# A guard moved from GpSimd to VectorE in a four-layer graph kernel, and the engines' orders set anew

## What was changed

`norm_power` on GpSimd loses its first instruction, the maximum with the smallest square; VectorE has it as a stage of its own. Beside that, the lists of four engines are put in another order. No other instruction is added or removed. The diff, cut to the guard and to the moves from the first norm on that bear on the middle and the late part:

```diff
             def norm_power(g, half):
                 n, at = half_of(half, g), of_half(half)
-                pool.wait_ge(ev["ssu_ready"], n)
-                Q.tensor_scalar(T[g][:, 14, at], T[g][:, 16, at], MIN_NORM ** 2, None, ALU.max).then_inc(ev["nu_sq"], 1)
                 pool.wait_ge(ev["nu_sq"], n)
                 Q.tensor_tensor(T[g][:, 17:19, at], ..., ALU.pow).then_inc(ev["nu_ready"], 1)
...
+            def norm_guard(g, half):                                  # VectorE
+                at = of_half(half)
+                dve.wait_ge(ev["ssu_ready"], half_of(half, g))
+                V.tensor_scalar(T[g][:, 14, at], T[g][:, 16, at], MIN_NORM ** 2, None, ALU.max).then_inc(ev["nu_sq"], 1)
...
@@ GpSimd
             batch_norms()
             gate_biases()
+            own_loops(0)
             rest_of_gate_weights()
             masked_weights(1, 2)
-            own_loops(0)
-            own_loops(1)
             plain_weights()
             masked_weights(1, 3)
             kept_state(0)
             rstd(0, 0, 0)
+            own_loops(1)
             rstd(0, 0, 1)
...
             norm_power(0, 0)
+            degree_power(0, 0)
             norm_power(0, 1)
-            degree_power(0, 0)
...
@@ ScalarE
             deviation_and_rstd(1, 0, 4)
             support_norms(0, 0)
+            artanh_log(1, 0, 4)
             support_norms(0, 1)
-            artanh_log(1, 0, 4)
             sigmoid_and_tanh_tables()
...
@@ VectorE
+            first_norm_stats(0, 0)
+            rest_of_messages(1)
+            norm_moments(0, 0, 0)
             conv_residual(1)
-            rest_of_messages(1)
-            first_norm_stats(0, 0)
-            norm_moments(0, 0, 0)
-            rest_of_conv(1)
             first_norm(0, 0)
             first_norm_stats(0, 1)
+            rest_of_conv(1)
...
             norm_moments(1, 0, 0)
+            attention_degree(1)
+            second_norm_shift(0, 0)
             tangent_factor(0, 0, 2)
-            attention_degree(1)
+            attention_scale(1, 0)
             tangent_series(0, 0, 2)
+            attention_scale(1, 1)
+            first_residual(0, 1)
+            first_residual_stats(0, 1)
             tangent_scale(0, 0, 2)
-            attention_scale(1, 0)
-            first_residual(0, 1)
-            second_norm_shift(0, 0)
-            attention_scale(1, 1)
-            first_residual_stats(0, 1)
             norm_moments(1, 0, 1)
             tangent(0, 0)
+            first_residual(1, 0)
             tangent_factor(0, 2, 4)
+            first_residual_stats(1, 0)
             tangent_series(0, 2, 4)
             tangent_scale(0, 2, 4)
-            first_residual(1, 0)
+            first_residual(1, 1)
+            norm_moments(1, 1, 0)
+            first_residual_stats(1, 1)
             tangent(0, 1)
-            first_residual(1, 1)
-            first_residual_stats(1, 0)
-            first_residual_stats(1, 1)
-            norm_moments(1, 1, 0)
             norm_moments(1, 1, 1)
-            second_norm_shift(0, 1)
             tangent_factor(1, 0, 4)
+            norm_guard(0, 0)
             tangent_series(1, 0, 4)
             tangent_scale(1, 0, 4)
...
@@ TensorE
+            kept_warm(2)
             attended(0, 0, 0)
             attended(0, 0, 1)
-            attended(0, 1, 0)
             attention_degree(1, 0)
             attention_degree(1, 1)
-            kept_warm(2)
+            attended(0, 1, 0)
             attended(0, 1, 1)
-            kept_warm(2)
-            kept_warm(2)
             attended(1, 0, 0)
             attended(1, 0, 1)
+            kept_warm(2)
             attended(1, 1, 0)
             attended(1, 1, 1)
+            kept_warm(2)
+            supports(0, 0, 0)
             supports(0, 1, 0)
-            supports(0, 0, 0)
...
```

More of the change, by code:

```diff
@@ L639, in _ @@
             leading_sum_weights(0)
+            squares(0)
             leading_sum_weights(1)
@@ L642, in _ @@
             leading_even_weights()
-            squares(0)
+            messages(0)
             parts(0)
-            messages(0)
             squares(1)
@@ L653, in _ @@
             exps(1, 0)
+            exps(1, 1)
             leading_gate_weights()
-            exps(1, 1)
             exps(1, 2)
             exps(1, 3)
+            sigmoid_and_tanh_tables()
             summed_messages(0)
-            sigmoid_and_tanh_tables()
             convolved(0)
+            reset_gate(0)
             update_gate(0)
             kept_gate(0)
-            reset_gate(0)
             new_state(0, 0)
@@ L667, in _ @@
             convolved(1)
+            reset_gate(1)
             update_gate(1)
             kept_gate(1)
-            reset_gate(1)
             first_norm_by_features(0, 0)
@@ L682, in _ @@
             first_norm_by_features(1, 1)
+            sigmoids(0, 3)
+            keys(1, 0)
             linear(0)
-            sigmoids(0, 3)
             queries(1)
-            keys(1, 0)
+            linear(1)
             keys(1, 1)
@@ L689, in _ @@
             sigmoids(1, 1)
+            sigmoids(1, 2)
             scaled_attention(0, 0)
-            sigmoids(1, 2)
+            sigmoids(1, 3)
             scaled_attention(0, 1)
-            sigmoids(1, 3)
-            linear(1)
             exp_and_log_tables()
             deviation_and_rstd(0, 0, 2)
-            artanh_log(0, 0, 2)
             scaled_attention(1, 0)
             scaled_attention(1, 1)
+            artanh_log(0, 0, 2)
+            second_norm(0, 0)
             deviation_and_rstd(0, 2, 4)
-            second_norm(0, 0)
             artanh_log(0, 2, 4)
@@ L704, in _ @@
             support_norms(0, 0)
+            artanh_log(1, 0, 4)
             support_norms(0, 1)
-            artanh_log(1, 0, 4)
             sigmoid_and_tanh_tables()
             support_tanh(0, 0)
+            second_norm(0, 1)
             support_tanh(0, 1)
-            second_norm(0, 1)
             support_norms(1, 0)
             second_norm(1, 0)
-            second_norm(1, 1)
             support_tanh(1, 0)
             support_norms(1, 1)
+            second_norm(1, 1)
             support_tanh(1, 1)
@@ L1059, in _ @@
                 V.memset(X1T[g][96:P, :], 1.0)
+            first_weights()
             rest_of_x(0, 0)
-            first_weights()
             rest_of_x(0, 1)
@@ L1076, in _ @@
             rest_of_h1(0)
+            rest_of_h1(1)
             stacked(0)
-            rest_of_h1(1)
+            stacked(1)
             odd_difference()
-            stacked(1)
+            leading_odd_weights()
+            conv_part(0)
+            rest_of_odd_weights()
             masked_weights(0, 0)
             masked_weights(0, 1)
-            leading_odd_weights()
             masked_weights(0, 2)
-            rest_of_odd_weights()
             masked_weights(0, 3)
-            conv_part(0)
             conv_part(1)
             rest_of_messages(0)
+            conv_residual(0)
             masked_weights(1, 0)
+            rest_of_conv(0)
             masked_weights(1, 1)
-            conv_residual(0)
-            rest_of_conv(0)
             reset(0)
@@ L1124, in _ @@
             attention_degree(0)
+            masked_attention(1, 1)
             attention_scale(0, 0)
-            masked_attention(1, 1)
             attention_scale(0, 1)
@@ L1159, in _ @@
             tangent(1, 0)
+            second_norm_shift(0, 1)
+            tangent(1, 1)
+            norm_guard(0, 1)
+            second_residual(0, 0)
             degree_guard(0, 1)
-            tangent(1, 1)
-            second_residual(0, 0)
             second_residual_stats(0, 0)
@@ L1166, in _ @@
             second_residual(0, 1)
-            second_norm_shift(1, 1)
-            degree_mask(0)
+            norm_guard(1, 0)
+            degree_guard(1, 0)
             second_residual_stats(0, 1)
@@ L1171, in _ @@
             norm_moments(2, 0, 1)
-            degree_guard(1, 0)
+            second_norm_shift(1, 1)
             second_residual(1, 0)
-            degree_guard(1, 1)
+            norm_guard(1, 1)
             scaled_norm(0, 1)
             second_residual_stats(1, 0)
+            degree_guard(1, 1)
             third_norm_shift(0, 0)
@@ L1179, in _ @@
             second_residual(1, 1)
+            degree_mask(0)
             second_residual_stats(1, 1)
-            third_norm_shift(0, 1)
             norm_moments(2, 1, 1)
             scaled_norm(1, 0)
+            third_norm_shift(0, 1)
             scaled_norm(1, 1)
+            degree_mask(1)
             last_residual(0, 0)
             last_norm_stats(0, 0, 2)
-            third_norm_shift(1, 0)
             last_residual(0, 1)
             last_norm_moments(0, 0, 2)
+            third_norm_shift(1, 0)
             last_norm_stats(0, 2, 4)
@@ L1192, in _ @@
             third_norm_shift(1, 1)
-            degree_mask(1)
             output(0, 0, 2)
@@ L1478, in _ @@
             kept_warm(6)
+            messages(0, 0)
             kept_warm(2, K[1])
```

(51 more changed lines are left out.)

## What the kernel has to compute

```python
x = _layernorm(x + _L0(x, adj, ...))   # 17-tap convolution, exp(-distance) messages, GRU gates
x = _layernorm(x + _L1(x, adj, ...))   # sigmoid attention, normalized by degrees d ** -0.5
x = _layernorm(x + _L2(x, adj))        # hyperbolic: below
x = _layernorm(x + _L3(x, adj, mask))  # relu(D^-1/2 (A+I) D^-1/2 (x W^T + b))
# _L2
n = max(norm(x), 1e-15);  x_tangent = artanh(min(n, 1 - 1e-7)) * x / n
u = adj @ x_tangent                    # the supports
m = max(norm(u), 1e-15);  y = project(tanh(m) * u / m)
# _L3
deg = (adj + eye).sum(-1);  dis = (deg + 1e-8) ** -0.5
```

## The kernel as it stood

| | |
|---|---|
| median of 3 runs | 107.03 us (106.09 to 108.32) |
| the profiled execution's own time, and its span | 107.26 us, 104.3 us |
| PE (TensorE matmuls) busy | 95.5 us, 92% |
| DVE (VectorE) busy | 75.3 us, 72% |
| ACT (ScalarE) busy | 59.0 us, 57% |
| POOL (GpSimd) busy | 43.5 us, 42% |
| chain that ended last | PE 67%, DVE 15%, ACT 5%, DMA 5% |

### Profiler output for the unedited kernel

The page is one execution under the profiler, slowest core; times in us unless marked ns, Lnnn a source line. Parts: engine busy times, 40 slices in busy tenths (PEclk is TensorE's granted clock), DMA queues, the critical chain, the costliest instruction groups (busy, mean ns, idle before and its releaser), DMA issues.

```text
span 104.3 us, 1869 instructions; the slowest of 8 cores (103.0 to 104.3 us)
## 1 busy us (share of the span) xinstructions
PE 95.5 (92%) x568; PEld 76.7 (74%) x568; DVE 75.3 (72%) x268; ACT 59.0 (57%) x137; POOL 43.5 (42%) x80
## 2 busy tenths in 40 slices
PE   4879999999999999999979999999999989999810
PEld 3568899987689976678844546479799969889700
DVE  3235999989529620697688972577989699899991
ACT  4119879578342315443855764496480587559830
POOL 7610000001999703104522475465500298991551
PEclk9999999999999999999999999999999999999998
DMA  2599999700000000000000000000000000000033
GB/s 76 133 260 298 294 323 341 224 9 0 0 0 9 0 0 0 0 0 0 0 3 0 0 3 6 0 0 0 0 0 3 6 0 0 0 0 0 5 98 101
DMA packets 3757, 5.72 MB, mean 55 GB/s; under 512 B 290, under 2 KB 1828, under 8 KB 3748
## 3 DMA queue, kind: packets, MB, share of 16 engines
q1 hardware_dynamic: 3748, 5.61, 17.9%
HBM read 5.09 MB, written 0.52 MB: 54 GB/s over the span
## 4 chain that ended last, share of the span: by engine, by line
PE 67%; DVE 15%; ACT 5%; DMA 5%; issue 2%; POOL 1%; SPq 1%; POOLq 1%; ACTq 0%; DVEq 0%
PE PS_CONV L1233 12%; PE PS_D L1227 11%; PE PS_D L1328 7%; PE PS_K L1233 6%; DMA X_IN<-in_xT 5%; PE PS_K L1227 3%; PE PS_K L1424 3%; DVE A L904 2%; DVE LATE L924 2%; PE PS_CONV L1251 2%; PE PS_K L1402 2%; PE PS_D L1296 2%; PE PS_K L1462 2%; PE PS_D L1251 2%; PE PS_D L1244 2%
## 5 line engine op out<-in xcount | busy, mean ns | idle before, releaser
L388 POOL TENSOR_TENSOR WL<-LATE,WH 128x1152 fp32r<-128x1152 f32 x1 | 3.2, 3246 | 19.8 <-ACT WH L503 19.8
L1233 PE MATMUL PS_CONV<-H1H,WH 128*128 128x256 f32 x36 | 11.5, 319 | 0.0
L399 POOL TENSOR_TENSOR SD<-MV,POW 128x2 f32<-128x2 f32 x8 | 6.0, 757 | 11.6 <-DVE MV L799 11.5
L1233 PE MATMUL PS_CONV<-H1L,WH 128*128 128x256 f32 x36 | 10.2, 282 | 0.0
L1233 PE MATMUL PS_CONV<-H1H,WL 128*128 128x256 f32 x36 | 10.1, 282 | 0.0
L904 DVE TENSOR_TENSOR A<-A,ADJ 128x512 f32<-128x512 f32 x8 | 7.1, 892 | 3.7 <-ACT A L583 3.7
L1240 PE MATMUL PS_D<-ONER 128*128 128x512 f32 x22 | 7.6, 478 | 1.4 <-POOL ONER L331 1.4
L1328 PE MATMUL PS_D<-A,MSG 128*128 128x512 f32 x16 | 7.8, 592 | 0.0
L1233 PEld LDWEIGHTS PS_CONV<-H1H,WH 128*128 128x128 f32 x36 | 6.8, 189 | 1.3 <-issue 0.7
L1233 PEld LDWEIGHTS PS_CONV<-H1L,WH 128*128 128x128 f32 x36 | 6.8, 188 | 0.8 <-issue 0.7
L1233 PEld LDWEIGHTS PS_CONV<-H1H,WL 128*128 128x128 f32 x36 | 6.8, 189 | 0.0
(11 more groups left out here) (247 smaller groups left out, 308.3 us busy)
## 6 DMA issues: line engine op xcount, KB each, us to landing
ADJ<-in_adjT SPq DMA_DIRECT2D x2, 1024.0 KB, 12.4
LATE<-in_even SPq DMA_DIRECT2D x1, 576.0 KB, 7.3
LATE<-in_gates SPq DMA_DIRECT2D x1, 576.0 KB, 11.9
LATE<-in_odd SPq DMA_DIRECT2D x2, 256.0 KB, 5.7
out<-OUT SPq DMA_DIRECT2D x3, 128.0 KB, 1.8
X_IN<-in_xT SPq DMA_DIRECT2D x2, 128.0 KB, 3.8
X_IN<-in_xT SPq DMA_DIRECT2D x1, 256.0 KB, 5.8
WF<-in_plain SPq DMA_DIRECT2D x1, 256.0 KB, 12.5
```

Source lines behind the costliest of these rows:

```text
L388: Q.tensor_tensor(WL[:, S_IH:S_ALL], W_GATES, WH[:, S_IH:S_ALL].bitcast(F32), ALU.subtract).then_inc(rest_gates, 1)
L399: Q.tensor_tensor(SD[g][:, layer, 1, of_half(half)], MV[g][:, layer, 2, of_half(half)], POW[:, 1, 0:2], ALU.pow).then_inc(ev[f"ln{layer}_r ...
L1233: last = mm(out, w[:, at_col + k * P:at_col + (k + 1) * P], h[:, k:k + PH], start=(k == 0 and i == 0), stop=(k == count - 1 and i == 2))
```

## Measured

Change in run time: +1.5%.

Side by side with the kernel before, the changed kernel took 107.97 us (median of 4 runs, 107.82 to 109.41) against 107.61 us (median of 4, 106.09 to 108.32). The ratio is 1.0152, with a 95% interval of 1.0092 to 1.0213: slower by 1.0 to 2.3 us. The ratio leaves out executions in a slower state, such as those of 108.19 and 108.32 us of the kernel before, and so isn't the ratio of the two medians. The prediction had been 0.9 us faster.

A forecast was written before the change was run, and what follows sets the result against it. TensorE was to bound up to about 53 us and 85 to 98 us, VectorE's small instructions 65 to 85 us. Gains of 0.5, 0.2 and 0.3 us less 0.1 us gave -0.9 us: 106.1 us, between 104.8 and 107.3 us.

The forecast's parts named there:

- TensorE bounds the start and the end, VectorE's small instructions the middle: Whole kernel: TensorE back to back to about 53 us, VectorE's chain paces 65 to 85, TensorE full 85 to 98.
- Four instructions of 0.08 us are added to VectorE; most of this is off the path: Guards moved to VectorE: 1.3 us off GpSimd, about 0.08 us each on VectorE, mostly off the path after 85 us.
- The hole of 0.60 us ahead of the first tangent factor is filled by the second graph's degrees, and the attended sums start earlier, which wins 0.5 us: VectorE ahead of the first tangent factor: degrees fill the idle time, scales let attended sums start earlier, about 0.5 us won.
- The second hole of 0.68 us stays: VectorE ahead of the last tangent factor: its 0.68 us of idle time remains.
- The logarithm ahead of two support norms wins 0.2 us: ScalarE: the logarithm goes ahead of two support norms, about 0.2 us won.
- One guard ahead of the series costs 0.1 us: VectorE: one guard placed ahead of the series costs 0.1 us.
- 0.3 us of TensorE's 0.56 us wait at the queries may go: TensorE's 0.56 us wait at 53.57 us: some of it may go, 0.3 us won.
- The feared way to the slow side: Convolution remainder behind the first norm, first support guard stalling VectorE ahead of the tangent series: together about 1.2 us, giving 108.2.

## Afterwards

### Why the prediction was wrong

**The main cause.** The change made the kernel slower, 1.0152 of the kernel before (1.0092 to 1.0213), where 0.9 us of gain had been forecast. By the records the time from a core's first matmul of the summed taps to VectorE's last instruction (the counted time, median of the eight cores) rose by 0.92 us. The new orders, from which the gain was to come, bring most of this: with the new orders kept and the guards back on GpSimd, the counted time still rose by 0.79 us (ratio 1.0052, 1.0010 to 1.0093). By the records the guards on VectorE add the other 0.13.

Of the 0.92 us, 0.64 hang on how many instructions stand ahead in VectorE's list, and not on what they compute. With four unrelated instructions taken off VectorE's start, and the moved guards and new orders left as they are, the counted time fell from 91.19 to 90.55 us, and the kernel was at 1.0010 of the kernel before (0.9967 to 1.0053). With four instructions that nobody needs put into VectorE's old list, it rose from 90.27 to 90.91 us, again 0.64. The loss has two places, and the two parts of the change bring one each.

- The new orders bring a hole of 0.30 us between two instructions of 128x2 in the tangent scale that otherwise follow within 0.03 us. In the five kernels tried that have it (0.30 to 0.32 us) the instruction behind it is the 149th that VectorE's records list; in the five without, the kernel before among them, the same step is the 145th. The four more ahead of it are two residuals of the second graph and their statistics, which the new order puts there; with the guards back on GpSimd the hole is 0.32 us. It stands on VectorE's chain ahead of the second graph's supports.
- The guards bring a longer tail. The time from the last linear layer to the end is 3.95 to 4.01 us in all six kernels tried whose VectorE list has four instructions more, and 3.64 or 3.65 us in all four others, whatever the orders. In the records of the kernel after, VectorE comes to the last moments 0.22 us later behind the last linear layer; GpSimd's last power begins 0.21 us later and takes 0.64 us and not 0.55, together 0.30.

The remaining 0.28 us go to the new orders, net of what the guards save on the way: 0.10 up to the second graph's supports, 0.19 from there to the last linear layer (13.78 us for that stretch against 13.59), and nothing behind it.

**"TensorE bounds the start and the end, VectorE's small instructions the middle": held for the middle, failed for the end.** TensorE's wait for the tangent tiles followed VectorE's list in each kernel tried, and a hole of 0.3 us there moved the supports by 0.27 to 0.32 us. But behind the supports, too, VectorE and GpSimd set the time: the place of one guard moved the last linear layer by 1.2 us, and the guards made the tail 0.30 us longer.

**"Four instructions of 0.08 us are added to VectorE; most of this is off the path": failed.** Their length was about right (behind three of the four the next instruction begins after 0.05 to 0.07 us), but their number alone costs the 0.30 us of the tail. There is a second price, for their place: with the guards alone moved, in the old orders, VectorE's list came to one of them so late that GpSimd idled 1.28 us for it and VectorE then 1.37 us for the power and tanh behind it, and the kernel was at 1.0152 (1.0108 to 1.0197). With that one guard put ahead, the idle time was 0.18 us and the ratio 1.0037 (0.9981 to 1.0092). The new orders avoid this second price: up to the last linear layer, the guard on VectorE is 0.17 us better in them than the guard on GpSimd (87.24 against 87.41 us).

**"The hole of 0.60 us ahead of the first tangent factor is filled by the second graph's degrees, and the attended sums start earlier, which wins 0.5 us": failed, and with it the sign turned.** The hole was filled, and the second graph's attended sums did start 0.60 us earlier (62.84 against 63.44 us from the same first matmul). The end got nothing of it. From the first residual to the second graph's supports the time was 14.59 us before, 14.51 after, and 14.25 in the kernel after with the four unrelated instructions taken off: about 0.3 us was won in this stretch, and the new hole of 0.30 us took it back. VectorE's idle time in the stretch shows the same: 2.22 us before, 2.17 after, 1.91 without the new hole. And 0.50 us had been lost ahead of the stretch. The early part of the new order puts the first graph's scaled attention further back on VectorE and on ScalarE, and a pair of filler matmuls ahead of the sums on TensorE; the first graph's sums, which the scaled attention releases, began 0.49 us later (56.68 against 56.19), and VectorE waited 0.61 us for them. (What the filler pair alone costs wasn't tried.) The degrees were ready for the hole because VectorE came to it that much later: with the old early order and the new late one, VectorE waited 0.76 us for TensorE's degrees instead.

**"The second hole of 0.68 us stays": held**, at 0.74 us.

**"The logarithm ahead of two support norms wins 0.2 us": failed.** In the kernel after the logarithm was done at about 84.0 us, and VectorE's own series reached the product with it only at 84.28. In the kernel before, too, it was done ahead of the product (83.79 and 83.91). VectorE was last both times, so the term is zero.

**"One guard ahead of the series costs 0.1 us": about right.** The guard begins at 83.51 and the next step at 83.56, and less than a tenth is lost in the chain.

**"0.3 us of TensorE's 0.56 us wait at the queries may go": failed.** The wait is still 0.56 us. The queries start 0.18 us earlier (41.31 against 41.49, counted in the same way) for work ahead of it, and that is lost again at the attended sums.

**The feared way to the slow side** was the second graph's remainder of the convolution behind the first norm, with a stall at the first guard. Neither occurred: the first norm waited 0.23 us and not 0.63. The loss came from elsewhere.

What stays open: the timed ratio allows 1.0 to 2.3 us, and the records account for 0.92. The spans of the cores on record agree with the 0.92: the median core took 104.65 us after (median of 4 executions) and 103.88 before (40 executions beside the experiments), a difference of 0.8 us. The metric goes by the slowest core, and what that adds can't be told from four executions. For the same reason it stays open why the timed ratios with and without the guards on VectorE, 1.0152 and 1.0052, lie further apart than the 0.13 us of the records.

### What to carry to other kernels

An instruction moved to an engine whose list of small instructions sets the pace is not priced by its busy time: ask where in that list it will stand, who waits for its result, and what one more instruction shifts behind it. The same holds for an instruction that a new order moves ahead of another. A hole is worth its length only if what is put into it is ready by then and nothing ahead was delayed to make it so; follow the chain for one more wait. When a small loss has no owner in the dependencies, add a few unneeded instructions to the old kernel, or take a few unrelated ones out of the new, before blaming the order.

### What the runs showed that was not expected

VectorE's list has places where the engine pauses though all data is there, and by the runs they go with the number of the instruction and not with its operation. In the kernel after, with the new orders and the guards on GpSimd, with the guards on VectorE and the late part of the new orders, with four unneeded instructions added on GpSimd, and with four in VectorE's old list, the pause was 0.30 to 0.32 us ahead of the 149th instruction of the records. In the kernel before, the 149th is the second of a pair that scales the tangent tiles by 128x128 (0.59 us for the two), and no pause is seen there. In the records of the queues that load instructions, a packet starts about 0.6 us behind the end of each pause. For the kernel after, core 4, where the pause ends at 78.89, it is the queue's only packet that starts between 79.3 and 79.7 us (packets, MB, share of 16 engines in that window):

```profile
q14 instruction: 1, 0.01, 8.6%
```

It starts at 79.52. With four unneeded instructions in VectorE's old list, the pause ends at 77.53 and the packet starts at 78.13. In the kernel before, with no pause, it starts at 79.54, 0.55 us behind the 149th instruction. The next packet belongs to the tail. In the six kernels with the longer tail VectorE's first late moments are the 245th instruction of the records, with 0.06 to 0.17 us of idle time ahead of them and the packet 0.58 to 0.63 us behind their start; in the four others they are the 241st, with no idle time. The reading that the pause is the step to the next block of VectorE's instructions, seen where only short instructions surround it and hidden under a 128x128 one, fits all these rows; no run tried it apart from the number of instructions.

The Trainium skill, "Runtime: NRT & Kernel Launch", section "Instruction fetch mechanics", says that an engine's instructions are streamed in blocks by a queue of its own and that crossing from one block to the next is mostly hidden. If the reading above is right, the traces agree for the kernel before, where no pause is seen at the 149th instruction, and differ for the kernel after, where 0.30 us were in plain view.

In the kernels before and after, GpSimd's power took 1.01 to 1.12 us for 128x4, 0.70 us (median) for 128x2, and 0.55 or 0.64 us for one column; no run says why the last has two values.
